# A graph layer on eight cores: x in five transfers, fp32 message units, other whole tiles

**Profile.** The page is one execution under the profiler, slowest core; times in us unless marked ns, Lnnn a source line. Parts: engine busy times, 40 slices in busy tenths (PEclk is TensorE's granted clock), DMA queues, the critical chain, the costliest instruction groups (busy, mean ns, idle before and its releaser), DMA issues.

```text
span 459.8 us, 7420 instructions; the slowest of 8 cores (455.4 to 459.8 us)
## 1 busy us (share of the span) xinstructions
PE 432.9 (94%) x1836; PEld 320.8 (70%) x1836; DVE 373.6 (81%) x538; ACT 358.6 (78%) x462; POOL 0.8 (0%) x8
## 2 busy tenths in 40 slices
PE   3799989989989999999999999999999999999995
PEld 2687666666777777787786686766767676767864
DVE  2699888787788879898887798969998976674993
ACT  4499687578679889899885789879989966476591
POOL 0000000000000000000000000000000000000000
PEclk9899999999999999999999999999999999999999
DMA  7999999999999998879878978999999999990000
GB/s 197 279 341 336 323 298 327 338 311 335 341 337 320 336 337 266 293 251 334 280 234 296 311 248 283 306 325 318 310 364 296 357 323 335 316 352 28 1 1 23
DMA packets 36472, 128.82 MB, mean 280 GB/s; under 512 B 4304, under 2 KB 4560, under 8 KB 36432
## 3 DMA queue, kind: packets, MB, share of 16 engines
q1 hardware_dynamic: 36432, 128.35, 85.1%
HBM read 128.07 MB, written 0.26 MB: 279 GB/s over the span
## 4 chain that ended last, share of the span: by engine, by line
PE 72%; DMA 15%; DVE 6%; issue 3%; ACT 3%; SPq 1%; DVEq 0%; ACTq 0%
PE ps L843 17%; PE ps L837 16%; PE ps L838 16%; PE ps L830 16%; DMA raw<-adj_nat 13%; PE ps L796 2%; PE ps L860 2%; DMA x<-x_in 2%; ACT hi L647 2%; PE ps L889 2%; DVE s_lo L784 1%; DVE s_hi L784 1%; DVE lo_slot L784 1%; SPq L497 1%; DVE bn L661 1%
## 5 line engine op out<-in xcount | busy, mean ns | idle before, releaser
L647 ACT ACTIVATE hi<-raw 128x1024 fp32r<-128x1024 f32 x201 | 206.8, 1052 | 50.4 <-PE ps L843 24.2
L837 PE MATMUL ps<-hi,node_hi 128*128 128x512 f32 x280 | 114.4, 409 | 3.6 <-ACT hi L647 2.6
L838 PE MATMUL ps<-hi,node_lo 128*128 128x512 f32 x280 | 109.8, 392 | 0.0
L784 DVE TENSOR_TENSOR lo_slot<-raw,hi 128x1024 fp32r<-128x1024 f32 x65 | 79.4, 1222 | 11.8 <-ACT hi L647 7.6
L837 PE MATMUL ps<-hi,s_hi 128*128 128x512 f32 x176 | 80.9, 459 | 0.0
L838 PE MATMUL ps<-hi,s_lo 128*128 128x512 f32 x176 | 68.8, 391 | 0.0
L830 PE MATMUL ps<-raw,s_whole 128*128 128x512 f32 x140 | 65.8, 592 | 0.0
L837 PEld LDWEIGHTS ps<-hi,node_hi 128*128 128x128 f32 x280 | 52.9, 189 | 18.4 <-issue 8.2
L838 PEld LDWEIGHTS ps<-hi,node_lo 128*128 128x128 f32 x280 | 52.9, 189 | 11.6 <-issue 1.4
L784 DVE TENSOR_TENSOR s_hi<-raw,hi 128x1024 fp32r<-128x1024 f32 x42 | 51.3, 1222 | 11.5 <-ACT hi L647 9.2
L784 DVE TENSOR_TENSOR s_lo<-raw,hi 128x1024 fp32r<-128x1024 f32 x42 | 51.4, 1223 | 7.8 <-ACT hi L647 3.9
(11 more groups left out here) (78 smaller groups left out, 502.2 us busy)
## 6 DMA issues: line engine op xcount, KB each, us to landing
raw<-adj_nat SPq DMA_DIRECT2D x128, 512.0 KB, 12.8
raw<-adj_t SPq DMA_DIRECT2D x112, 512.0 KB, 7.2
x<-x_in SPq DMA_DIRECT2D x8, 256.0 KB, 11.8
out<-x SPq DMA_DIRECT2D x1, 256.0 KB, 2.1
w_sb<-w_in SPq DMA_DIRECT2D x1, 64.0 KB, 6.7
b_sb<-b_in SPq DMA_DIRECT2D x1, 64.0 KB, 7.5
ev_sb<-evals SPq DMA_DIRECT2D x1, 16.0 KB, 7.4
t_sb<-t_in SPq DMA_DIRECT2D x1, 0.5 KB, 7.1
```

The lines of the kernel that those rows point to most:

```text
L647: nc.scalar.activation(hi_of(u), source(u), ACT.Copy).then_inc(hi_done, 1)
L784: nc.vector.tensor_tensor(lo_of(u), source(u), hi_of(u).bitcast(F32), ALU.subtract).then_inc(lo_done, 1)
L837: nc.tensor.matmul(ps[:, bank, :], still_hi[:, tile, :], moving, start=first, stop=False)
L838: nc.tensor.matmul(ps[:, bank, :], still_lo[:, tile, :], moving, start=False, stop=False)
```

**Starting point.**

- the profiled execution's own time; its span: 461.33 us; 459.8 us (cores 455.4 to 459.8)
- busy: PE, DVE, ACT: 432.9 (94%), 373.6 (81%), 358.6 (78%) us
- moved by DMA: 128.82 MB, mean 280 GB/s
- whole units: 44 of 272: 4 spectrum, 40 diffuse
- mean of one hi pass on ACT (L647); of one lo pass on DVE (L784): 1.05 us; 1.22 us
- VectorE passes of one weight group (L766, L772, L778): 0.69, 1.22, 1.22 us
- small inputs: four issues on the queue of the stream (L497): from 3.62 to 6.77 us
- last chunk's last diffuse pair of matmuls starts; last message pair starts: 430.82; 454.45 us

**Reference program.**

```python
h = relu(layernorm(x))                               # x: 4096 x 128, adj: 4096 x 4096
spec = einsum('nk,nc->kc', adj, h)                   # spectrum
x = x + einsum('nk,kc->nc', adj, exp(-evals * t)[:, None] * spec)    # diffuse
h = relu(layernorm(x))
msg = h @ W + B
weights = where(adj < 1, exp(-(1 / adj - 1) ** 2 / 0.5), 0)
out = x + weights @ msg                              # message
```

**Change tried.** x comes in five transfers (chunks 0, 1, 2-3, 4-5, 6-7) from an input laid out in pairs of chunks, at units 0, 3, 5, 16 and 32; evals and t come at unit 20, W and B at unit 100, each pair on its own semaphore. All message units are whole, reading the biased message from where the bias add writes it. In the spectrum, tiles 0 to 3 are whole in place of tile 20; in the diffusion, groups 3 and 8 in place of 2, 4, 6, 8 and 10. That makes 48 whole units: 16 spectrum, 16 diffuse, 16 message. Messages 0, 1 and 2 stand in chunks 5, 6 and 7 (before, message 0 in chunk 7). Weight groups start at least 10 units apart rather than 6. The last chunk's tail steps on ScalarE and VectorE stand at unit u + 2 rather than u + 5 to u + 13. The kept transposes of segment 0 stand at their own unit and are copied out by ScalarE.

```diff
-MSG_CHUNKS = 5
+X_LOADS = {0: (0, 1), 3: (1, 1), 5: (2, 2), 16: (4, 2), 32: (6, 2)}
+EVALS_AT, T_NEG_AT, COEF_AT, W_AT = 20, 36, 40, 100
-MESSAGES_IN = {7: 0}
+MESSAGES_IN = {5: 0, 6: 1, 7: 2}
-KEPT_BY_DVE = (0, 1, 4, 6)
+KEPT_BY_DVE = (4, 6)
-WHOLE_TILES = (20,)
-WHOLE_GROUPS = (2, 4, 6, 8, 10)
+WHOLE_TILES = (0, 1, 2, 3)
+WHOLE_GROUPS = (3, 8)
 def is_whole(u):
-    return kind == SPECTRUM and UNITS[u][2] in WHOLE_TILES or kind == DIFFUSE and UNITS[u][2] in WHOLE_GROUPS
+    return kind == MESSAGE or kind == SPECTRUM and UNITS[u][2] in WHOLE_TILES or \
+        kind == DIFFUSE and UNITS[u][2] in WHOLE_GROUPS
 # tail_at(m), m == LAST
-        steps = {"copy": u + 5, "turn": u + 1, "add": u + 5, "ln": u + 7, "exp": u + 7, "centre": u + 9,
-                 "turn_h2": u + 7, "relu": u + 12, "msg": u + 9, "bias": u + 13, "hi": END, "lo": END}
+        steps = {step: u + 2 for step in ("copy", "add", *LN_LAGS, "centre", "relu", "bias")}
+        return steps | {"turn": u + 1, "turn_h2": u + 6, "msg": u + 7}
 # keep_at(n)
-    steps = {"turn": max(u - 3, 0) if first else u - 1, "act": None, "dve": None}
+    steps = {"turn": u if first else u - 1, "act": None, "dve": None}
     if n in KEPT_BY_DVE:
-        return steps | {"dve": max(u - 1, 0)}
-    return steps | {"act": u if first else u + 5}
+        return steps | {"dve": u + 1}
+    return steps | {"act": u + 2 if first else u + 5}
-WEIGHT_SPACE = 6
+WEIGHT_SPACE = 10
-    x_in = nc.dram_tensor("x_in", [P, TILES, C], F32, kind="ExternalInput").ap()
+    x_in = nc.dram_tensor("x_in", [CHUNKS // 2, P, 2 * BLOCK, C], F32, kind="ExternalInput").ap()
 # sync engine
-                for c in range(CHUNKS):
-                    if u == max(2 * c, BLOCK * SEGMENTS[0][1] // PIECES * c - 16):
-                        sp.dma_start(block_of(x, c), block_of(x_in, c)).then_inc(x_here[c], 16)
-                if u == 3:
-                    for dst, src in ((ev_sb, evals), (t_sb, t_in), (w_sb, w_in), (b_sb, b_in)):
-                        sp.dma_start(dst[:, :], src).then_inc(small_here, 16)
+                if u in X_LOADS:
+                    c, count = X_LOADS[u]
+                    at = c % 2 * BLOCK
+                    sp.dma_start(x[:, c * BLOCK:(c + count) * BLOCK, :],
+                                 x_in[c // 2, :, at:at + count * BLOCK, :]).then_inc(x_here[c], 16)
+                if u == EVALS_AT:
+                    for dst, src in ((ev_sb, evals), (t_sb, t_in)):
+                        sp.dma_start(dst[:, :], src).then_inc(evals_here, 16)
+                if u == W_AT:
+                    for dst, src in ((w_sb, w_in), (b_sb, b_in)):
+                        sp.dma_start(dst[:, :], src).then_inc(w_here, 16)
 # scalar engine: the messages' hi part
-                for m in here(TAIL_AT, "hi", u):
-                    act.wait_ge(msg_biased, m + 1)
-                    wait_messages_room(act, m)
-                    nc.scalar.activation(messages_of(node_hi, m), rows[:, m % 2], ACT.Copy)\
-                        .then_inc(msg_hi_ready, 1)
 # vector engine: bias, and the messages' lo part
-                    nc.vector.tensor_tensor(rows[:, m % 2],
+                    nc.vector.tensor_tensor(messages_of(m),
                                             ps[:, MSG_BANK, :].rearrange("p (b c) -> p b c", b=BLOCK),
                                             b_sb[:, :].unsqueeze(1).broadcast_to([P, BLOCK, C]),
-                                            ALU.add).then_inc(msg_biased, 1)
-                for m in here(TAIL_AT, "lo", u):
-                    dve.wait_ge(msg_hi_ready, m + 1)
-                    nc.vector.tensor_tensor(messages_of(node_lo, m), rows[:, m % 2],
-                                            messages_of(node_hi, m).bitcast(F32), ALU.subtract).then_inc(msg_ready, 1)
+                                            ALU.add).then_inc(msg_ready, 1)
```

More of the change, by code:

```diff
@@ L129, in split_part, with split_chunks @@
     tiles = [i for i in range(BLOCK) if BLOCK * c + i not in whole]
+    if not tiles:
+        return None
     assert tiles == list(range(tiles[0], tiles[-1] + 1))
     return tiles[0], tiles[-1] + 1
+SPLIT_CHUNKS = [c for c in range(CHUNKS) if split_part(c, WHOLE_TILES)]
+def split_chunks(c):
+    return sum(k < c for k in SPLIT_CHUNKS)
 SPLIT = [u for u in range(END) if not is_whole(u)]
@@ L154, in ln_at @@
     end = max(BLOCK * SEGMENTS[0][1] // PIECES * c - 1, 0)
-    start = min(max(end - LN_SPAN, 1), end)
+    start = min(max(end - LN_SPAN, 2 * c - 1, 0), end)
     return {step: start + lag * (end - start) // lags["h_lo"] for step, lag in lags.items()}
@@ L170, in tail_at @@
     if m == LAST:
-        steps = {"copy": u + 5, "turn": u + 1, "add": u + 5, "ln": u + 7, "exp": u + 7, "centre": u + 9,
-                 "turn_h2": u + 7, "relu": u + 12, "msg": u + 9, "bias": u + 13, "hi": END, "lo": END}
-        return {step: u + 5 for step in LN_LAGS} | {step: u + 7 for step in ("nr1", "nr2", "nr3", "rstd", "shift")} | \
-            steps
+        steps = {step: u + 2 for step in ("copy", "add", *LN_LAGS, "centre", "relu", "bias")}
+        return steps | {"turn": u + 1, "turn_h2": u + 6, "msg": u + 7}
     if m in (0, LAST - 1):
@@ L177, in tail_at @@
                  "nr1": u + 11, "nr2": u + 11, "nr3": u + 12, "rstd": u + 12, "shift": u + 12, "centre": u + 16,
-                 "turn_h2": u + 13, "relu": u + 19, "msg": u + 16, "bias": u + 20, "hi": u + 23, "lo": u + 24}
+                 "turn_h2": u + 13, "relu": u + 19, "msg": u + 16, "bias": u + 20}
         return steps
     steps = {"copy": u + 5, "turn": u + 3, "add": u + 8, "centre": u + 24, "turn_h2": u + 22, "relu": u + 28,
-             "msg": u + 26, "bias": u + 31, "hi": u + 35, "lo": u + 36}
+             "msg": u + 26, "bias": u + 31}
     return {step: u + 9 + lag for step, lag in LN_LAGS.items()} | steps
@@ L301, in build_program @@
     x_here = [sem(f"x_here{c}") for c in range(CHUNKS)]
-    small_here = sem("small_here")
+    evals_here = sem("evals_here")
+    w_here = sem("w_here")
     raw_here = [sem(f"raw_here{i}") for i in range(RAW)]
@@ L324, in build_program @@
     h_ready = sem("h_ready")
+    h_whole_ready = sem("h_whole_ready")
     spec_copied = sem("spec_copied")
@@ L335, in build_program @@
     msg_summed = sem("msg_summed")
-    msg_biased = sem("msg_biased")
-    msg_hi_ready = sem("msg_hi_ready")
     msg_ready = sem("msg_ready")
@@ L362, in build_program @@
     assert len(lo_slots[True]) == LO and max(WHOLE_K) < TILES - UNIT // C
-    assert MSG_CHUNKS * BLOCK + UNIT // C <= TILES - len(WHOLE_TILES)
     def lo_of(u):
@@ L476, in parts_of, with messages_of @@
         return tensor[:, first:first + end - begin, :]
[L478 to L485, removed]
+    def messages_of(m):
+        return h_whole[:, :, :] if m == 0 else block_of(x, m)
     with ctx, nc.Block() as block:
@@ L564, in _ @@
                     if c >= 2:
-                        act.wait_ge(h_ready, c - 1)
+                        act.wait_ge(h_ready, split_chunks(c - 1))
                     centre(c, block_of(x, c))
@@ L570, in _ @@
                     act.wait_ge(centred, c + 1)
[L571 to L576, removed]
+                    if c not in SPLIT_CHUNKS:
+                        nc.scalar.activation(block_of(h_whole, WHOLE_TILES.index(BLOCK * c) // BLOCK),
+                                             rows[:, c % 2], ACT.Relu).then_inc(h_whole_ready, 1)
+                        continue
+                    nc.scalar.activation(block_of(node_hi, SPLIT_CHUNKS.index(c)), rows[:, c % 2], ACT.Relu)\
                         .then_inc(h_hi_ready, 1)
@@ L581, in _ @@
                     nc.scalar.activation(*kept(n), ACT.Copy).then_inc(act_kept, 1)
-                if u == 12:
-                    act.wait_ge(small_here, 64)
+                if u == COEF_AT:
+                    act.wait_ge(evals_here, 32)
                     act.wait_ge(t_ready, 1)
@@ L608, in _ @@
                     if m >= 2:
-                        act.wait_ge(msg_ready, m - 1)
+                        act.wait_ge(msg_summed, m - 1)
                     nc.scalar.activation(sums_of(m), ps[:, m % 2, :], ACT.Copy).then_inc(acc_copied, 1)
@@ L699, in _ @@
                 for c in here(LN_AT, "stats", u):
-                    dve.wait_ge(x_here[c], 16)
+                    dve.wait_ge(x_here[c if c < 2 else c - c % 2], 16)
                     ln_stats(c, block_of(x, c))
@@ L707, in _ @@
                 for c in here(LN_AT, "h_lo", u):
-                    dve.wait_ge(h_hi_ready, c + 1)
-                    begin, end = split_part(c, WHOLE_TILES)
+                    if c not in SPLIT_CHUNKS:
+                        continue
+                    dve.wait_ge(h_hi_ready, split_chunks(c) + 1)
+                    nth = SPLIT_CHUNKS.index(c)
                     nc.vector.scalar_tensor_tensor(
[L712 to L715, removed]
+                        out=block_of(node_lo, nth), in0=rows[:, c % 2], scalar=0.0,
```

(35 more changed lines are left out.)

**After the run.** New time over old: 0.9842, so faster.

| | before | after |
|---|---|---|
| median | 462.44 us (462.19 to 463.68, 4 runs) | 455.44 us (454.59 to 455.92, 4 runs) |
| profiled execution's own time; its span | 461.33; 459.8 us | 455.69; 454.2 us (cores 450.9 to 454.2) |
| busy PE, DVE, ACT | 432.9, 373.6, 358.6 us | 432.5, 360.6, 352.8 us |

The ratio is 0.9842, 95% interval 0.9822 to 0.9862: 1.6% faster, 7.0 us between the medians.

A forecast was written before the change was run, and what follows sets the result against it. Bound by transfers to 150 us, later by TensorE with VectorE close. Start -2, spectrum +2.2, own rows -1.1, chunks 1-4 -1, 5-6 +4.7, 7 -0.4, end -4.4: sum -2.0, so 460.6 us, range 456 to 466.

The forecast's parts named there:

- The sum: Whole kernel: all terms from start to end added up, -2.0 us, so 460.6 us.
- the discount for VectorE: Chunks 1 to 4: TensorE saves 1.1 us a chunk, VectorE gets 3.7 more; only 1 us of 4.4 counted.
- The rival named: Chunks 1 to 4: VectorE-bound, about 1.5 us over before each, 467.6 us; chance of slower by over 0.3%: 0.28.
- The wider spacing: Chunks 1 to 4: VectorE has little room even with the weights spaced wider; no size given.
- The start: First 10 us: without the four small issues about 2 us come back, as transfers set the pace to 150 us.
- The rest of the spectrum: Of 12 more whole units, six vanish in segment one's idle time, six later cost 2.2 us; own rows -1.1.
- own rows: The core's own rows: three units become split, -1.1 us.
- Messages and end: Chunks 5 and 6 together +4.7 us, chunk 7 -0.4, the end after chunk 7 -4.4.

**Why the prediction had the direction and fell short in size.**

The kernel takes 455.4 us where 462.4 had been measured before; 460.6 was predicted, with a range of 456 to 466, so the time lies just below the range, and the gain is 7.0 us. The main cause of the gain: 24 diffuse units, 21 in chunks 1 to 7 and three among the core's own rows, are split into a hi and a lo part rather than computed whole in fp32. A split unit is 0.36 us shorter on TensorE (1.36 us for 1.72), 8.6 us for the 24, and the kernel gets nearly all of it: with the five whole groups put back alone it took 464.0 us, 8.5 more. The gain is there only because two other parts of the change keep VectorE and ScalarE ahead: with the weights closer again it took 460.2 us, with the message part of before put back 466.7, slower than before any change. The kernel before with nothing but its whole groups changed was not run.

The sum was -2.0 us; the stages, means of the cores in the profiled executions, came to -6.0. Point by point:

- **The failed step** is the discount for VectorE. The prediction worked out that TensorE saves 1.1 us a chunk in chunks 1 to 4, 4.4 in all, and counted only 1.0, since VectorE had "little room". Chunks 2, 3 and 4 gave 3.3 us (25.47 to 24.37 each), and with the stretch that ends with chunk 1's sums, 3.9: that is 2.9 of the 4 us missed. VectorE was indeed full, busy 20.00 us from 310 to 330, but busy beside TensorE is not ahead of it in the chain: a lo part need only be there in time, and with the wider spacing it was. A discount needs a wait of TensorE that would appear; none was named.
- **The rival named** (VectorE makes chunks 1 to 4 about 1.5 us longer each than before, 467.6 us) did not happen. The kernel with the message part of before put back took 466.7 us, but that the two numbers lie close is chance: its chunks 1 to 4 took 1.3 us more than before where the rival has 6.0, and its chunks 5 to 7 5.2 more. What held it up was not the passes but one wait: ScalarE could not copy a chunk's sums until VectorE had written the lo part of the message two chunks back, 18.6 us of idle time on ScalarE in place of the 6.2 us before. With the biased message in a place of its own and every pass kept, the kernel took 456.5 us. The prediction did not see that the removed hi and lo steps also held a buffer and tied one engine to the other.
- **The wider spacing** of the weight steps was mentioned without a price, and it is what the discount turned on. With the spacing of before put back the kernel took 4.7 us more, and chunks 1 to 4 lost all they had gained (0.3 us more than before the change; on the slowest core TensorE waited 2.8 us for VectorE's lo parts between 270 and 330 us). With 11 split units a chunk instead of 14 the same spacing costs nothing: 464.2 us against 464.0, with chunks of 25.47 us in both.
- **The start**: 2 us were predicted from taking the four small loads (evals, t, W, B) out of the first 10 us, by the rate of one core there. Segment 0, the first of the spectrum's three, did end 1.8 us earlier, so the size was right by luck, not for that reason: with the small inputs early again the kernel took 455.4 us, as without, and segment 0 ended 0.3 us later, well within the 124.1 to 125.4 us over which the kernels with the small inputs late spread. Which of the other parts (x in five transfers, whole tiles 0 to 3 at the head, the kept transposes) brings it was not tried. The granted clock hardly explains it: before, its mean over a stretch of 10 us fell below 1.00 on five of the eight cores between 10 and 30 us (on one to 0.68 from 10 to 20 us) and after on none, but that one core was among the three that ended segment 0 first.
- **The rest of the spectrum** was to cost 1.1 us (2.2 for later whole tiles, less 1.1 for own rows) and gave 0.2. Segment 2 cost 0.5; segment 1 got 0.7 shorter. Longer units do not vanish in segment 1: with the five whole groups put back, one more whole unit there and two more in segment 2, each of the two took 0.7 us more. What did shrink in segment 1 is TensorE's idle time, from 1.9 to 1.1 us on the mean of the cores; which part of the change brings that was not tried.
- **Messages and end**: chunks 5 to 7 were to cost 4.3 us and cost 5.0; the end was to save 4.4 and saved 5.0. Both terms were near. Together they give nothing, and whole against split messages without the wait gives little: 455.4 and 456.5 us, with means of the cores' spans of 452.1 and 451.9 us. Of the 11.3 us that putting the message part back cost, 10.2 are the held buffer.

TensorE's busy time is a poor guide here: 432.9 us before, 432.5 after, 432.6 in the run of 466.7 us. It does show the whole groups (440.6 us with them put back), but not what the waits cost. The Trainium skill, Perfetto Trace Analysis, section Identifying the Most-Contended Engine, warns that matmul busy time is not a good measure of how close a kernel is to its roofline, as matmuls are pipelined. The traces agree that it is a bad measure, with three times up to 11 us apart at one busy time; that pipelining is the reason no run here shows.

**What to carry to other kernels.**

Count an engine's load against another only through a wait that it would cause on the bounding engine; two engines can both be full, and then the place of the steps and the buffers between them decide: here 4.7 us by spacing and 10.2 by one buffer. When a run lands near a rival's number, look whether it lost the time in the rival's place. When a change removes a step, ask what that step was holding and who waited for it. Measure stages from marks in the bounding engine's own order, on all cores, and not by copies that another engine makes when it gets round to it.

**What the runs showed that had not been expected.**

In the kernel after, VectorE is busy for 20.00 of 20 us while TensorE is also busy for 20.00 and the transfers run at 331 GB/s. None of them is visibly slower for it: a lo pass takes 1.21 to 1.22 us there, as over the whole kernel, and a whole unit 1.72 us.

What a core has moved by 20 us ranges from 4.7 to 5.4 MB over the cores of one execution of the kernel before, and there it goes with the end: the three cores with 5.4 MB had spans of 455.4 to 456.8 us, the five with 4.7 to 5.0 MB 458.5 to 459.8. In the profiled execution of the kernel after (5.1 to 5.4 MB) this is gone, and its slowest core had moved 5.4 MB. Each is one execution, and why it differs was not tried.
